# Two attention stages of 16 steps: a loop of blocks with barriers, or one program

## The diff under test

Each attention stage becomes one block with 16 steps written out, from the maxima of step 0 to the values of step 15. The barriers between, and the block ends with their waits, are gone; semaphores count on from step to step. Loads of step 0 move out of the setup block to the start of the long block, and SyncE waits for them before it issues those of step 1. Addresses become constants, and the load of step 0 that the loop's last pass repeated (step 16 modulo 16) falls away.

```diff
-                    src = scr["qk"][which]...[bass.ds(step * HG, HG), :, part, :]
+                    src = scr["qk"][which]...[step * HG:(step + 1) * HG, :, part, :]
...
-                load(sp, 0, 0, qk_in[0])                    # setup block
...
-                sp.wait_ge(qk_in[0], 16 * ROW_LOADS)
...
-        def part_of_program(steps, loads, block, exp=True, maximum=True):
...
+        def slots():
+            return [(n, n // U - 1, n % U) for n in range((STEPS + 1) * U + 2)]
...
+        with nc.Block() as block:
             @block.sync
...
+                load(sp, 0, 0, qk_in[0])
+                sp.wait_ge(qk_in[0], 16 * ROW_LOADS)
                 for n, k, u in slots():
+                    if u == 0 and 0 < k < STEPS:
+                        sp.wait_ge(s_done, 2 * k * U)
+                        if k >= 2:
+                            sp.wait_ge(pv_done, (k - 1) * U)
+                    if u < 2 and k + 2 < STEPS:
+                        load(sp, k + 2, (k + 2) % BUFS, qk_in[(k + 2) % BUFS], operands=(u,))
+                    if u == 2 and k + 1 < STEPS:
+                        load_v(sp, k + 1, (k + 1) % BUFS, v_in[(k + 1) % BUFS])
...
-                if n_low:
-                    fetch(n_low - 1)
-                for k in range(K):
-                    if loads[k] is not None:
-                        sp.wait_ge(qk_in[k], 16 * ROW_LOADS)
-                        sp.wait_ge(v_in[k], 16 * V_LOADS)
-                    if maximum:
-                        for g in range(QG):
-                            sp.wait_ge(low_in[k][g], 16)
-                if exp:
-                    for i in range(2):
-                        sp.wait_ge(out_done[i], 16 * OUTS * K)
+                        if n_low == STEPS * QG:
+                            fetch(n_low - 1)
+                for i in range(2):
+                    sp.wait_ge(out_done[i], 16 * OUTS * STEPS)
...
-                    if half == 0 and k and u == last_unit.get(g - 1, -1) + 1:
-                        pe.wait_ge(low_in[k - 1][g], 16)
+                    if half == 0 and u == last_unit.get(g - 1, -1) + 1:
+                        pe.wait_ge(low_in[buf][g], 16 * arrivals(k))
...
+                    if i == 0:                              # maxima
+                        pe.wait_ge(qk_in[buf], 16 * ROW_LOADS * arrivals(k))
...
-        with nc.Block() as block:
-            part_of_program([0], [((1, 1), (0, 0))], block, exp=False)
-        m.barrier_and_clear()
-
-        with nc.Fori(0, LOOPS) as i:
-            with nc.Block() as block:
-                part_of_program([BUFS * i + k for k in range(BUFS)],
-                                [(((BUFS * i + k + 2) % STEPS, (k + 2) % BUFS), (BUFS * i + k + 1, (k + 1) % BUFS))
-                                 for k in range(BUFS)], block)
-            m.barrier_and_clear()
-
-        with nc.Block() as block:
-            part_of_program([STEPS - 1], [None], block, maximum=False)
         m.barrier_and_clear()
```

More of the change, by code:

```diff
@@ L41 @@
 BUFS = 3
-LOOPS = (STEPS - 1) // BUFS
 Q_BLOCKS = [0, 1, 0, 1, 2, 0]
@@ L711, in attention_phase @@
         low_kept = [m.sem(f"low_kept{i}") for i in range(LOWS)]
-        low_in = [[m.sem(f"low_in{k}{g}") for g in range(QG)] for k in range(BUFS)]
+        low_in = [[m.sem(f"low_in{k}_{g}") for g in range(QG)] for k in range(BUFS)]
         out_done = [m.sem(f"out_done{i}") for i in range(2)]
@@ L724, in load @@
                 for i, part in enumerate(blocks):
-                    src = scr["qk"][which].rearrange("o h d p s -> (o h) d p s")[bass.ds(step * HG, HG), :, part, :]
+                    src = scr["qk"][which].rearrange("o h d p s -> (o h) d p s")[step * HG:(step + 1) * HG, :, part, :]
                     sp.dma_start(dst[i:ROWS:len(blocks), buf, :, PAD:PAD + S],
@@ L729, in load_v @@
         def load_v(sp, step, buf, arrived):
-            src = scr["v"].rearrange("s (t c) -> t s c", t=STEPS)[bass.ds(step, 1)]
+            src = scr["v"].rearrange("s (t c) -> s t c", t=STEPS)[:, step]
             for i, first in enumerate((0, WQ) if windows else (PAD,)):
@@ L735, in load_v @@
                 sp.dma_start(dst.rearrange("p u j c -> p u (j c)"),
-                             src[:, first:first + S].rearrange("o (u p) c -> p (o u) c", p=P)).then_inc(arrived, 16)
+                             src[first:first + S].rearrange("(u p) c -> p u c", p=P)).then_inc(arrived, 16)
         with nc.Block() as block:
@@ new lines, in slots, with exp_at, turned_in, copied_in @@
+        def slots():
+            return [(n, n // U - 1, n % U) for n in range((STEPS + 1) * U + 2)]
+        def exp_at(k):
+            return 0 <= k < STEPS
+        def turned_in(n):
+            return [(k, g) for k in range(STEPS) for g in range(QG) if k * U + turn_at[g] == n]
+        def copied_in(n):
+            return [(k, g) for k in range(STEPS) for g in range(QG) if (k + 1) * U + last_unit[g] + 1 == n]
+        def arrivals(k):
+            return k // BUFS + 1
+        order = []
@@ new lines, in attention_phase @@
+        for n, k, u in slots():
+            todo = [(k + 1, "job", i) for i in jobs_at[u]] if k + 1 < STEPS else []
+            after = min(2, (len(todo) + 1) // 2) if k >= 0 else 0
+            before = len(todo) - after
+            if exp_at(k):
+                order.append((k, "scores", (u, 0)))
+            order += todo[:(before + 1) // 2]
+            if exp_at(k):
+                order.append((k, "scores", (u, 1)))
+            order += todo[(before + 1) // 2:before]
+            if 0 <= n - U - 1 < STEPS * U:
+                order.append(((n - U - 1) // U, "values", (n - U - 1) % U))
+            order += todo[before:]
+            order += [(x, "turn_top", g) for x, g in turned_in(n)]
@@ new lines, in attention_phase, with bank_of, wait_bank @@
+        ring = [x for x in order if x[1] in ("job", "turn_top")]
+        place = {x: n for n, x in enumerate(ring)}
+        reads_before = {}
+        for n, x in enumerate(ring):
+            reads_before[n] = reads_before.get(n - 1, {"job": 0, "turn_top": 0}) | {
+                x[1]: reads_before.get(n - 1, {"job": 0, "turn_top": 0})[x[1]] + 1}
+        def bank_of(*use):
+            return m_bank[place[use] % M_RING]
+        def wait_bank(pe, *use):
+            n = place[use] - M_RING
+            if n >= 0:
+                what = ring[n][1]
+                pe.wait_ge({"job": m_free, "turn_top": low_done}[what], reads_before[n][what])
@@ L834, in fetch @@
                     sp.wait_ge(low_kept[n % LOWS], 16 * (n // LOWS + 1))
-                    sp.dma_start(QA[ROWS:ROWS + PARTS, max_buf[k], :, PAD + g * GW:PAD + (g + 1) * GW],
-                                 scr["low"][n]).then_inc(low_in[k][g], 16)
+                    sp.dma_start(QA[ROWS:ROWS + PARTS, k % BUFS, :, PAD + g * GW:PAD + (g + 1) * GW],
+                                 scr["low"][n % (BUFS * QG)]).then_inc(low_in[k % BUFS][g], 16)
+                load(sp, 0, 0, qk_in[0])
+                sp.wait_ge(qk_in[0], 16 * ROW_LOADS)
                 for n, k, u in slots():
[L840 to L850, removed]
+                    if u == 0 and 0 < k < STEPS:
[6 more added lines that the diff above has]
+                        load_v(sp, k + 1, (k + 1) % BUFS, v_in[(k + 1) % BUFS])
                     for _ in turned_in(n):
                         sp.wait_ge(low_done, n_low + 1)
-                        sp.dma_start(scr["low"][n_low].rearrange("r j (t q) -> (r j t) q", t=TG),
+                        sp.dma_start(scr["low"][n_low % (BUFS * QG)].rearrange("r j (t q) -> (r j t) q", t=TG),
                                      low[:, n_low % LOWS, :]).then_inc(low_kept[n_low % LOWS], 16)
@@ L865, in _ @@
                             for j in range(HG):
-                                sp.dma_start(scr["out"].rearrange("(s j) d n -> s j d n", j=HG)[
-                                    bass.ds(steps[k], 1), j, :, cols].rearrange("o d n -> (o d) n"),
+                                sp.dma_start(scr["out"][k * HG + j, :, cols],
                                     o_sb[32 * j:32 * j + D, half, :]).then_inc(out_done[half], 16)
-                            sp.dma_start(scr["sums"][bass.ds(steps[k] * HG, HG), cols],
+                            sp.dma_start(scr["sums"][k * HG:(k + 1) * HG, cols],
                                          o_sb[D:P:32, half, :]).then_inc(out_done[half], 16)
-                if n_low:
-                    fetch(n_low - 1)
-                for k in range(K):
-                    if loads[k] is not None:
-                        sp.wait_ge(qk_in[k], 16 * ROW_LOADS)
-                        sp.wait_ge(v_in[k], 16 * V_LOADS)
-                    if maximum:
-                        for g in range(QG):
-                            sp.wait_ge(low_in[k][g], 16)
-                if exp:
-                    for i in range(2):
-                        sp.wait_ge(out_done[i], 16 * OUTS * K)
+                for i in range(2):
```

(60 more changed lines are left out.)

## The program it belongs to

```python
x = x + attn_a(layernorm(x)) @ w_proj + b_proj      # keys within 32 positions of the query
x = x + layernorm(x) @ (CB * SCB / 127).T + b_ffn
x = x + attn_b(layernorm(x)) @ Wo                   # causal, q and k get a positional encoding
x = x + layernorm(x) @ (CB * SCB / 127).T + b_ffn
# attn: softmax(q k^T * scale, masked) v for each head
```

## Baseline

| | |
|---|---|
| median of 3 runs | 3160.97 us (3159.26 to 3164.11) |
| the profiled execution | 3169.8 us, span 3168.0 us |
| mean granted TensorE clock | 0.916 of full speed |
| TensorE (PE) busy | 2685.0 us, 85% |
| VectorE (DVE) busy | 2116.9 us, 67% |
| ScalarE (ACT) busy | 1702.1 us, 54% |
| DMA queue of the kernel's own transfers | 305.48 MB, 38.0% of 16 engines' span |

### Profiler output for the unedited kernel

One profiled execution on the slowest core, in us unless ns is written; L12 is line 12 of the kernel. 1 busy time (PEld: TensorE's weight loads), 2 busy tenths in 40 slices (PEclk: granted clock), 3 DMA queues, 4 the chain that ended last, 5 costly groups with the idle time before them and its releaser, 6 DMA issues. The chain is left out here.

```text
span 3168.0 us, 62539 instructions
## 1 busy us (share of the span) xinstructions
PE 2685.0 (85%) x22340; PEld 1376.8 (43%) x22404; DVE 2116.9 (67%) x6687; ACT 1702.1 (54%) x2375; POOL 478.0 (15%) x1074
## 2 busy tenths in 40 slices
PE   5865667664899958999899999999899989998678
PEld 4753455543799812333233323333333323332168
DVE  4435567653566457888688877888688868884056
ACT  4651334333466601666566666666566656666523
POOL 3541111111555410000000000000000000000043
PEclk9986888887899955999899999999899989999889
DMA  5567778774775452022112202220220221020184
GB/s 196 192 201 160 167 150 183 153 164 109 227 232 173 165 139 49 5 56 56 38 21 56 52 9 53 56 52 5 57 52 18 43 56 42 16 56 9 43 246 154
DMA packets 284615, 309.81 MB, mean 98 GB/s; under 512 B 124717, under 2 KB 236625, under 8 KB 284249
## 3 DMA queue, kind: packets, MB, share of 16 engines
q1 hardware_dynamic: 284280, 305.48, 38.0%
HBM read 199.45 MB, written 105.66 MB: 96 GB/s over the span
## 5 line engine op out<-in xcount | busy, mean ns | idle before, releaser
L985 ACT ACTIVATE causal_probs<-causal_s_bank 128x1024 f32<-128x1024 f32 (+3 forms) x1280 | 1090.6, 894 | 538.0 <-PE causal_s_bank L911 342.5
L1032 DVE TENSOR_REDUCE causal_part<-causal_m_bank 128x1 f32<-128x512 f32 x1536 | 1012.7, 686 | 182.2 <-PE causal_m_bank L954 171.9
L954 PE MATMUL causal_m_bank<-causal_KA,causal_QA 96*128 96x512 bf16 (+3 forms) x2560 | 820.2, 366 | 49.6 <-PEq L116 31.4
L911 PE MATMUL causal_s_bank<-causal_QA,causal_KA 99*128 99x512 bf16 (+3 forms) x2560 | 718.6, 352 | 59.3 <-issue 41.3
L938 PE MATMUL causal_o_bank<-causal_probs,causal_V 128*17 128x512 f32 (+3 forms) x5120 | 595.6, 537 | 0.4 <-ACT causal_probs L985 0.4
L1029 DVE CUSTOM_DVE_ANT_0 causal_junk<-causal_m_bank,causal_mask_q 128x128 bf16<-128x128 f32 (+3 forms) x1024 | 484.3, 483 | 148.1 <-PE causal_m_bank L954 148.1
L954 PEld LDWEIGHTS causal_m_bank<-causal_KA,causal_QA 96*128 96x128 bf16 x2560 | 213.1, 98 | 742.1 <-DVE causal_part L1032 343.4
L1021 DVE CUSTOM_DVE_ANT_0 window_junk<-window_m_bank,window_mask_q 128x192 bf16<-128x192 f32 x1024 | 295.0, 354 | 179.4 <-PE window_m_bank L951 174.9
L911 PEld LDWEIGHTS causal_s_bank<-causal_QA,causal_KA 99*128 99x128 bf16 x2560 | 244.3, 99 | 275.6 <-issue 60.2
L1054 POOL TENSOR_SCALAR causal_neg<-causal_top 128x16 f32<-128x16 f32 x64 | 16.2, 253 | 1676.3 <-DVE causal_top L1039 1676.3
L985 ACT ACTIVATE window_probs<-window_s_bank 128x1024 f32<-128x1024 f32 x128 | 130.7, 1023 | 234.3 <-PE window_s_bank L906 234.3
(11 more groups left out here) (152 smaller groups left out, 2856.7 us busy)
## 6 DMA issues: line engine op xcount, KB each, us to landing
window_QA<-q_parts SPq DMA_DIRECT2D x102, 256.0 KB, 4.8
window_KA<-k_parts SPq DMA_DIRECT2D x102, 256.0 KB, 6.4
causal_QA<-q_parts SPq DMA_DIRECT2D x102, 256.0 KB, 4.8
causal_KA<-k_parts SPq DMA_DIRECT2D x102, 256.0 KB, 6.6
window_V<-values SPq DMA_DIRECT2D x32, 544.0 KB, 7.3
q_parts<-first_parts SPq DMA_DIRECT2D x32, 384.0 KB, 2.8
k_parts<-first_parts SPq DMA_DIRECT2D x32, 384.0 KB, 3.8
q_parts<-middle_parts SPq DMA_DIRECT2D x32, 384.0 KB, 2.9
```

The source lines that it names most:

```text
L911: last = pe.matmul(bank[:, off:GW], KA[0:ROWS + PARTS, buf, j, PAD + kb * P:PAD + (kb + 1) * P], QA[0:ROWS + PARTS, buf, j, PAD + g * GW + ...
L954: last = pe.matmul(bank[:, 0:n], q_tile(t), KA[0:ROWS, buf, j, PAD + c * GW:PAD + c * GW + n], start=True, stop=True)
L985: act.activation(probs[:, n_pv % 2, 2 * half:2 * half + 2, off:GW], s_bank[:, n_half % 2, :, off:GW], ACT.Exp, scale=score_scale).then_inc ...
L1032: ins = dve.tensor_reduce(part[:, j, t, c:c + 1], bank[:, 0:n], AX, ALU.max)
```

## Measured

The edit saved 5.0% of the run time.

| | before | after |
|---|---|---|
| median | 3162.54 us (4 runs, 3159.26 to 3164.75) | 3003.56 us (4 runs, 2999.49 to 3011.07) |
| ratio, 95% interval | | 0.9499, 0.9483 to 0.9515 |
| profiled execution: span | 3168.0 us | 3009.3 us |
| mean granted TensorE clock | 0.916 | 0.937 |

A forecast was written before the change was run, and what follows sets the result against it. It took TensorE's idle time at the barriers to lie on the path: 161 us gross, less 33 us for maxima waits and 16 us for setup loads, 112 us net; 3161 - 112 = 3049 us, range 3010 to 3095 us.

The forecast's parts named there:

- Six of each are 75 and 62 us: TensorE's whole gaps at six barriers per attention stage: 12.46 us each in the window stage, 10.32 us in the causal one.
- I estimate 2 us for each of twelve: Behind each barrier gap, low clock and refilling of scores, exponentials and values cost 2 us; 24 us saved in all.
- Five passes with two more waits each, 33 us: Window stage: without barriers a pass's first step also waits for its maxima, 3.3 us per wait; 33 us lost.
- 89.4 us for a pass of the window loop: Three window steps with one 12.5 us gap; DMA busy 0.76 of it, so the queue is no hard limit yet.
- Its way to a slower kernel: Uninterrupted loads hold back all 64 window-stage maxima transfers about 6 us each: 318 us more, ending near 3334 us; slower 0.04.
- 8 us in each stage: Start of each attention stage: step 0's loads no longer run beside the setup; 8 us lost each, 16 us together.
- the two terms of the barrier: Savings at the twelve barriers: idle gaps of 75 and 62 us, plus 24 us for low clock and refill behind them.

## Looking back

### Why the prediction was wrong

The forecast was 112 us less time, and 159 us came. The main cause was named rightly: the six barriers in each attention stage. With the loop written out and the barriers kept the kernel took 3124.0 us; with them gone too, 3003.6 us. So barriers are 120 us of the 159, and the loop with its register addresses is 39 us. What failed were the sizes of the terms, and one term, the constant addresses, that was put at nothing. The record of before lacks 64 matmuls of the window stage (22340 matmuls, 22404 weight loads), so the gaps and waits of that stage before are taken below from the weight loads.

- "Six of each are 75 and 62 us" of idle gap, 137 us. The mechanism was right, the size 20 us too high (116.5 us): it multiplied an inner gap (12.46 and 10.32 us) by six, but the barriers ahead of and behind the loop, where nothing jumps back, had gaps of 7.2 and 8.6 us (window) and 5.2 and 6.8 us (causal). The totals by barrier that it had quoted, 65.5 and 53.3 us, were the whole gaps already; it took them for a part.
- "I estimate 2 us for each of twelve" behind the gap, 24 us: less than half of what it is. In the causal stage the saving beyond the gaps was 83.0 - 53.3 = 30 us, 5 us per barrier. In the window stage the kernel without barriers but with addresses from a register was 506.8 - 443.9 = 63 us shorter than before although its waits grew by 28 us; with the gaps at 63 us that leaves 63 + 28 - 63, some 27 us unrounded. Together 57 us. One part is the clock: after a causal gap TensorE ran at 1.2 GHz for most of 9 us, and 16 to 20 us came back when it was given matmuls to do while it waited at the barriers. The Trainium skill, "TensorE: Matmul & The Clock Gate", Part 1, says that the throttled state is the default one, that activity lifts it, and that there are two levels. The trace agrees: granted 0.50 right behind a causal gap (1574.7 to 1579.0) and 1.00 from 1584 on. The same part of the Trainium skill gives 215.7 ns from start to start at 512 columns and the full clock. The trace agrees: of the matmuls added at a causal barrier 22 took 4.92 us, less the 0.38 us of one, 216 ns for each of 21.
- "Five passes with two more waits each, 33 us" given back. The mechanism held: without barriers but with addresses from a register there were ten more waits for the maxima, and they rose from 60.2 us in 20 to 87.9 us in 30, by 28 us. The kernel as it was changed shows only 6.5 us of it (66.7 us in 30 waits), since the next point takes most of it away again. Beside this term the prediction took 89.4 us for a pass of the window loop; a pass took 92.7 us (384.98 to 477.7), 27 us per step without its gap and not 26. No term hangs on that. Its way to a slower kernel, about 6 us of waiting for each of 64 transfers of maxima, didn't come: 30 were waited for, the longest for 5.0 us.
- The step that the sum left out: constant addresses. The diff replaces addresses from a register by constants, and the prediction gave that nothing. With register addresses put back alone the kernel took 23 us more (3027.0 against 3003.6 us; 17 us by the profiled spans, 15 of them in the window stage and none in the causal one). In the window stage the loads, the stores and the small transfers of the maxima stand in one queue of SyncE, and TensorE waits for a small one that stands behind the loads: from a step's first Q load to its issue it was 14.6 us with registers and 13.3 us with constants (medians).
- "8 us in each stage" for the loads outside the setup, 16 us: nearly four times too high. The traces show 1.7 and 2.7 us more; with the loads put back the kernel took 3001.8 us, the same within its interval. Side by side had meant one behind the other on the same queue.

Together, in us (forecast in brackets): gaps -116.5 (-137), low clock and refill -57 (-24), waits for the maxima +28 (+33), setup +4 (+16), constant addresses -15 by the profiled spans (0), behind the stages -2 (0): -159. The low clock and refill of the window stage are what is left over in this sum and were not measured by themselves. Of the 47 us missed, the addresses are 15, the two terms of the barrier together 12, the setup 12, the waits 5, and the time behind the stages 2. All errors but that of the gap's size went the same way: the costs of the change were sized too high, the gain behind the gaps too low and a gain that stood in the diff was left out, and the range was built round that sum.

### What to carry to other kernels

A barrier inside a pipelined stage costs more than its idle gap: here 15.9 us per inner causal barrier with a gap of 10.3 us, the rest being the low clock (3.8 us) and idle time from emptying and refilling (2 us). Compare a period with a barrier to one without, not only the gap, and see that both hold the same number of matmuls; see too that a record is complete before its waits are compared with another's. When a loop is written out, look at the queue that issues the transfers too: if an engine waits for a small transfer that stands behind large ones, what the addresses cost counts. Moving a load "out of the shadow" of a setup costs little when both stand in the same queue.

### What the runs showed of the hardware

- The jump back of a loop whose body is thousands of instructions long showed as about 4.5 us of idle TensorE behind the barrier (12.1 to 7.5 us and 10.3 to 5.9 us when written out). SyncE went on sooner: in the causal loop it issued at 1571.44 and TensorE began at 1574.76, 3.3 us later; with the loop written out both began together (1540.95 and 1540.98).
- With addresses from a register SyncE took 4.26 us (median) to issue six Q loads in the window stage, with constants 3.80 us; for the six K loads behind them it was 4.07 and 4.26 us.
- About 5 to 6 us of matmuls whose results nobody reads, given to TensorE while it waits for a barrier, made the kernel 16 to 20 us faster (3124.0 to 3103.8 us): the clock held at 1.0 over the 1 us of idleness that was left.
